# The last residual addition moves from a closing stage into the last tiles of the final layer

### Which function is being tuned?

```python
def _L1_ffn_ref(x, Wqkv, q_scale, k_scale, Wo, ln_g, ln_b, W1, b1, W2, b2):
    for i in range(DEPTH):                      # DEPTH = 6
        x = attn_layer(shift_tokens(x), Wqkv[i], q_scale[i], k_scale[i], Wo[i]) + x
        x = ffn_layer(shift_tokens(x), ln_g[i], ln_b[i], W1[i], b1[i], W2[i], b2[i]) + x
    return x
...
x = x + _L0_xattn_ref(_layernorm(x, axis=-1), ctx_2048, ...)
x = x + _L0_ffn_ref(_layernorm(x, axis=-1), ...)
x = x + _L1_xattn_ref(ctx_2048, _layernorm(x, axis=-1), mask_BxS2_ik0, L1_xattn_b)
x = x + _L1_ffn_ref(_layernorm(x, axis=-1), ...)
return x
```

### What does the change do?

`finish` is gone. The synchronizing engine loads all of `x_kept` in one transfer over the memory of the projection weights `wq_hi`, after the last tile's `v_mix` and after the last projection. VectorE adds it with 256 columns at a time: directly behind the third last `ffn` step (number 93 of 0 to 95) it adds the 14 tiles whose result is ready, and behind the last two steps one tile each. Six stores follow, of four, four, four, two, one and one tiles, each when its tiles are added.

```diff
-def local_layers(nc, mem, w):
+def local_layers(nc, mem, w, out):
...
+        kept = wq_hi[:].bitcast(F32).rearrange("p c n -> p (c n)")[:, 0:NT * D]
...
             @block.sync
...
                         sp.dma_start(xs[0:1, n % 2, P:D], before).then_inc(arrived, 16)
+                    if (kind, n) == ("v_mix", TILES - 1):
+                        sp.wait_ge(chunk_full, 6 * TILES)
+                        sp.dma_start(kept, w["x_kept"]).then_inc(kept_in, 16)
+                for group in (range(0, 4), range(4, 8), range(8, 12), range(12, 14), range(14, 15), range(15, 16)):
+                    b, t = group[0] // T, group[0] % T
+                    sp.wait_ge(kept_added, group[-1] + 1)
+                    sp.dma_start(out[b, t * P:(t + len(group)) * P].rearrange("(t p) d -> p t d", p=P), x[:, group[0]:group[-1] + 1]).then_inc(stored, 16)
+                sp.wait_ge(stored, 16 * 6)
...
             @block.vector
...
                         nc.vector.tensor_tensor(x[:, n % NT], x[:, n % NT], out_bank(kind, n)[:, 0:D], ALU.add).then_inc(done, 1)
+                        if kind == "ffn" and n >= TILES - 3:
+                            dve.wait_ge(kept_in, 16)
+                            for i in range(NT - 2) if n == TILES - 3 else range(n % NT, n % NT + 1):
+                                dve.wait_ge(xf_done, TILES - NT + i + 1)
+                                nc.vector.tensor_tensor(x[:, i], x[:, i], kept[:, i * D:(i + 1) * D], ALU.add).then_inc(kept_added, 1)
...
-def finish(nc, mem, w, out):
...
-        local_layers(nc, mem, w)
-        finish(nc, mem, w, out)
+        local_layers(nc, mem, w, out)
```

More of the change, by code:

```diff
@@ L1608, in local_layers @@
                           "p_full xa_done xs_even xs_odd bn_done mv_done rstd_done xn_done xnt_full y_done yhi_done ylo_done ga_full gelu_done h_done "
-                          "f_full xf_done st_0 st_1 st_2 whi_done w_done wo_in w2_in cols_even cols_odd scale_in")
+                          "f_full xf_done st_0 st_1 st_2 whi_done w_done wo_in w2_in cols_even cols_odd scale_in kept_in kept_added stored")
         (setup, table, xt_full, xhi_done, xlo_done, chunk_full, sq_done, raw_done, cos_done, ss_max, ss_done, rot_done, add_done, pow_done, qn_done,
@@ L1612, in local_layers @@
          p_full, xa_done, xs_even, xs_odd, bn_done, mv_done, rstd_done, xn_done, xnt_full, y_done, yhi_done, ylo_done, ga_full, gelu_done, h_done,
-         f_full, xf_done, st_0, st_1, st_2, whi_done, w_done, wo_in, w2_in, cols_even, cols_odd, scale_in) = sems.all
+         f_full, xf_done, st_0, st_1, st_2, whi_done, w_done, wo_in, w2_in, cols_even, cols_odd, scale_in, kept_in, kept_added, stored) = sems.all
         stage_in, xs_in, cols_in = (st_0, st_1, st_2), (xs_even, xs_odd), (cols_even, cols_odd)
+        kept = wq_hi[:].bitcast(F32).rearrange("p c n -> p (c n)")[:, 0:NT * D]
         mask = stage[:, 0, 0:3 * P].rearrange("p (k q) -> p k q", k=3)
@@ L2141, in _ @@
                 dve.wait_ge(xf_done, TILES)
-        clear(nc, sems.all)
-def finish(nc, mem, w, out):
[L2147 to L2167, removed]
         clear(nc, sems.all)
```

### Where does the old version spend its time?

One profiled execution on the slowest core, in us unless ns is written; L12 is line 12 of the kernel. 1 busy time (PEld: TensorE's weight loads), 2 busy tenths in 40 slices (PEclk: granted clock), 3 DMA queues, 4 the chain that ended last, 5 costly groups with the idle time before them and its releaser, 6 DMA issues. The chain is left out here.

```text
span 4188.8 us, 87847 instructions
## 1 busy us (share of the span) xinstructions
PE 3849.4 (92%) x34540; PEld 3147.2 (75%) x34540; DVE 2599.9 (62%) x4911; ACT 2061.3 (49%) x3777; POOL 1897.0 (45%) x1668
## 2 busy tenths in 40 slices
PE   8886997499975999999999999999999999999996
PEld 4564554499964788788888888888888888888885
DVE  4465553644445766776667766776667766776663
ACT  2332554122233555565556555665555655665552
POOL 0011221000014665666666665666666665665651
PEclk9986876699956999999999999999999999999998
DMA  2000000100002100211002100211002100211001
GB/s 89 1 1 12 1 1 22 31 21 21 1 16 62 40 23 22 59 43 31 23 20 68 40 24 24 57 42 31 23 20 69 45 19 23 58 47 26 23 20 54
DMA packets 102005, 131.44 MB, mean 31 GB/s; under 512 B 27839, under 2 KB 73186, under 8 KB 101602
## 3 DMA queue, kind: packets, MB, share of 16 engines
q1 hardware_dynamic: 101602, 125.86, 10.8%
HBM read 63.62 MB, written 4.19 MB: 16 GB/s over the span
## 5 line engine op out<-in xcount | busy, mean ns | idle before, releaser
L2032 POOL TENSOR_TENSOR l_norm<-l_norm,l_minus_half 128x16 f32<-128x16 f32 x192 | 601.8, 3134 | 41.6 <-DVE l_norm L2081 30.5
L1813 PE MATMUL psum<-l_wq_hi,l_xT_hi 128*128 128x512 f32 x1152 | 510.5, 443 | 16.1 <-DVE l_xT_lo L2063 14.0
L2023 POOL TENSOR_TENSOR l_rot<-l_raw,l_turn 128x256 f32<-128x256 f32 x384 | 285.5, 743 | 521.5 <-ACT l_raw L1954 496.6
L2029 POOL TENSOR_TENSOR l_qr<-l_qr,l_rot 128x512 f32<-128x512 f32 x384 | 501.3, 1311 | 44.2 <-DVE l_qr L2072 23.1
L1815 PE MATMUL psum<-l_wq_hi,l_xT_lo 128*128 128x512 f32 x1152 | 457.9, 398 | 0.0
L1814 PE MATMUL psum<-l_wq_lo,l_xT_hi 128*128 128x512 f32 x1152 | 456.9, 397 | 0.0
L1977 ACT COPY l_probT<-psum 128x512 f32<-128x512 f32 x384 | 221.0, 589 | 438.0 <-PE psum L1856 437.9
L1953 ACT ACTIVATE l_sq<-psum 128x512 f32<-128x512 f32 x384 | 229.5, 598 | 301.2 <-PE psum L1815 289.4
L1886 PE MATMUL psum<-l_wo,l_oT 128*128 128x256 f32 x1536 | 347.1, 379 | 0.8 <-ACT l_oT L1982 0.8
L1905 PE MATMUL psum<-l_y_hi,l_w_hi 128*128 128x256 f32 x1056 | 316.7, 300 | 25.9 <-DVE l_h L2139 25.9
L1886 PEld LDWEIGHTS psum<-l_wo,l_oT 128*128 128x128 f32 x1536 | 291.3, 190 | 44.5 <-ACT l_oT L1982 1.0
(11 more groups left out here) (295 smaller groups left out, 9286.0 us busy)
## 6 DMA issues: line engine op xcount, KB each, us to landing
l_v_even<-l_v_odd SPq DMA_DIRECT2D x168, 264.0 KB, 3.7
l_stage<-L_ffn_Wqkv SPq DMA_DIRECT2D x72, 256.0 KB, 3.1
ex_w<-L_ffn_w SPq DMA_DIRECT2D x16, 512.0 KB, 4.7
l_wo<-L_ffn_Wo SPq DMA_DIRECT2D x6, 1024.0 KB, 5.4
l_xs<-x_all SPq DMA_DIRECT2D x96, 64.0 KB
l_xs<-x_all SPq DMA_DIRECT2D x96, 63.5 KB
xa_wkv<-L_xattn_Wkv SPq DMA_DIRECT2D x2, 2048.0 KB, 14.4
l_stage<-L_ffn_W SPq DMA_DIRECT2D x12, 341.0 KB, 4.3
```

Of the source, the lines that this page charges most:

```text
L1813: nc.tensor.matmul(dst, xT_tile(xT_hi, d, t), wq_hi[:, d, cut], start=(d == 0), stop=False)
L2023: nc.gpsimd.tensor_tensor(r3[:, :, 0:HALF], q3[:, :, HALF:DH], sn[:, :, 0:HALF].to_broadcast([P, 8, HALF]), ALU.mult)
L2029: nc.gpsimd.tensor_tensor(qr[:, n % 4], qr[:, n % 4], rot[:, n % 2], ALU.add).then_inc(add_done, 1)
L2032: nc.gpsimd.tensor_tensor(norm[:, n % 4], norm[:, n % 4], minus_half[:], ALU.pow).then_inc(pow_done, 1)
```

### How fast was the old version?

| | us |
|---|---|
| median of 3 runs | 4190.73 |
| the profiled execution's own time | 4190.5 |
| its span | 4188.8 |
| TensorE busy | 3849.4 (92% of the span) |
| VectorE busy | 2599.9 (62%) |
| ScalarE busy | 2061.3 (49%) |
| GpSimd busy | 1897.0 (45%) |

### Did it help?

The edit saved 0.62% of the run time.

The changed kernel takes 4163.88 us (median of 4 runs, 4161.12 to 4165.90) against 4190.06 us before (4 runs, 4186.88 to 4193.18): ratio 0.9938, 95% interval 0.9925 to 0.9950, so 26 us less. The forecast was 4171.5 us with a range of 4166 to 4177. The profiled execution after took 4163.14 us with a span of 4161.4 us, against 4190.5 and 4188.8.

A forecast was written before the change was run, and what follows sets the result against it. It saw the closing stage's chain of waits as the bound, 25 us behind the last feed-forward step. 4163.84 + 1.3 + 0.43 + about 2.7 + about 1.3 gave 4169.6, 19 us under 4188.8: 4190.7 becomes 4171.5 us, range 4166 to 4177.

The forecast's parts named there:

- The direction: Whole kernel: faster by over 0.2%, chance 0.96; within 0.2%, 0.03; slower, 0.01.
- the hidden load: Behind tile 95's copy: one 2 MB load starts near 4107, lands by 4123 after 15.6 us, ahead of first use at 4149.54.
- the stores beneath compute: Last pair of tiles: most stores of the result run beneath TensorE's work, leaving about 2.7 us for a last 128 KB store.
- The delay from the 14 additions: Last pair: 14 VectorE additions take 5 to 6 us, first product about 4 us late, TensorE's last block about 1.3 us later.
- The end: Behind 4163.84 + 1.3: last addition 0.43 us, 128 KB store about 2.7, closing about 1.3, giving 4169.6.
- That step 93 would be reached at the same moment after the copy: Before the last pair: copy at 4105.70 and additions from 4149.54 us, both taken unchanged from the old trace.
- That everything ahead of the last tiles would keep its times: All earlier stages: old trace's times kept, last copy into the value buffer at 4105.70 us; no shift in the sum.
- The strongest opposite case: Last tiles: 2 MB load delays their small transfers by over 19 us, about 4195 us; chance of slower 0.01.

### Why the prediction had the mechanism right and the size short

**The main cause** of the gain is the 25 us behind the last feed-forward step, of which 3.4 are left: in three traces of each kernel this stretch took 24.9 to 25.3 us before and 3.4 to 3.5 after. With the load alone moved early, 10.8 us stay behind the last feed-forward step instead of 25.0. With all of the change except that the 16 additions stand behind the last step, 10.1 stay. So the early load saved 14.2 us, and hiding 14 of the additions and most of the stores under the last pair saved another 6.7. The 0.7 between the two is a net figure: without the barrier and the separate stage the first store is issued 1.37 us behind the last feed-forward addition instead of 2.48, but the six stores then take 0.4 us longer to the end than the four did. Counted from the copy of tile 95 into the value buffer, the last transfer ahead of the changed code, to the end of the span, it is 82.7 to 83.3 us before and 60.8 us after, about 22.2 us less. The direction, the hidden load and the stores beneath compute came out as forecast.

**The size** was forecast as 19 us (4171.5 us) and measured as 26 (4163.88 us), outside the range of 4166 to 4177. The step that failed most is one that the sum put at nothing without a reason: it took the times of everything ahead of the last tiles over from a single trace. That is 6.1 of the 8.2 us by which the sum missed the span of the first traces (27.4 us measured, 19.2 in the sum); two terms that were sized too long are the other 2.1, and alone they would have left the time inside the range.

- *The delay from the 14 additions: TensorE's last block of matmuls was to start about 1.3 us later.* This term, which was given without a working, was mis-sized: the block started 0.2 us later relative to the feed-forward addition of step 93. The 14 additions took 4.78 us, not 5 to 6, and the first product came 3.1 us late, not 4. TensorE writes its results for the products into four PSUM banks in turn, so it met the late first product only at its fifth block, with 0.2 us of waiting, and the products had caught up by the last. With the additions moved to the end the stretch from step 93's addition to the last one took 14.30 us instead of 14.51, the same 0.2. That is 1.1 us of the miss. The Trainium skill, page "VectorE: DVE Perf Modes", section on the TRN2 errata, gives a float32 `tensor_tensor` (N + 151)/0.96 ns, measured there at 512 and 2048 columns, which makes an estimated 424 ns for 256. The trace agrees: one addition takes 420 to 430 ns. Back to back they start every (4.78 - 0.42)/13 = 0.335 us, and that spacing was the price here.
- *The end: 0.43 us for the last addition, about 2.7 us for a 128 KB store and about 1.3 us of closing.* Also mis-sized: the 128 KB store landed in 1.7 us, and about 1.2 us followed. The 2.7 were scaled down from 4.6 us, the median of four 512 KB stores that were issued one behind another and took 3.0 to 5.5 us. The last store went out alone; where two 128 KB stores followed others directly, with all additions at the end, their median was 3.0. From the end of the last feed-forward addition to the end of the span it was 3.4 us instead of 4.4: 1.0 us of the miss. The Trainium skill, page "DMA: Bandwidth & Descriptors", section "Anatomy of one DMA", fits GpSimd-issued transfers with a fixed 2.0 us plus a term by size; this store, issued from the SyncE queue and so not of that kind, took less than the fixed part in all.
- *That step 93 would be reached at the same moment after the copy.* It was reached 42.46 us behind the copy for tile 95, not 43.42: 1.0 us of the miss. In this stretch the granted clock went to 0.50 (1.2 GHz) while TensorE waited and came back later in the kernel before than in the changed one, as the last section shows.
- *That everything ahead of the last tiles would keep its times.* It did on average, but not in the trace: the copy for tile 95 came at 4100.59 us instead of 4105.70, 5.1 us of the miss. The runs do not show this to be an effect of the change. The kernel before reached that point at 4105.70, 4110.52 and 4106.08 us in three traces, the changed one at 4100.59, 4107.43 and 4111.88. The second stage began earlier in three of the four traces without the closing stage (335.3 to 335.4 us) than in all four with it (338.8 to 339.4), so a part of the change in that is not excluded, but no lasting gain shows: over all runs the median is 4188.8 us for the kernel before (32 runs) and 4167.5 for the changed one (10 runs), 21.3 us less and no more than the 22.2 that the end explains.

Part of this is luck. The first four runs of the changed kernel took 4161.12 to 4165.90 us, 26 us less than the kernel before; five later ones took 4167.43 to 4170.65, 19 us less (median 4169.71, ratio 0.9952, 0.9938 to 0.9966), and would have lain inside the range. The forecast of the mean was better than its first test, but its range left too little for a start that differs by up to 11 us between traces of one kernel. Why whole sets of runs start earlier or later is open.

The strongest opposite case, that the 2 MB load holds up the small transfers of the last tiles, did not happen: it landed in 9.5 us, where the sum allowed 15.6, about 2 us ahead of the next transfer (4111.3 and 4113.55), and that transfer was issued 12.96 us behind the copy for tile 95, against 12.97 before.

### What carries over to other kernels?

Read the stretch behind the last compute step as a sum of its own. A chain of load, wait, add and store at the end was paid in full here (25 us), and a load into memory that is no longer used cost nothing, since it landed before the next transfer was issued. Additions on an engine that another engine leads by a few buffers can cost far less than their duration: here 4.78 us of them cost 0.2. Count the buffers of lead on the engine that sets the end before adding the delay to the sum. When a change at the end is a few tenths of a per cent, compare the stretch from the last event ahead of the changed code to the end in several traces, and repeat the runs at another time: the unchanged start moved by up to 11 us here, half as much as the gain.

### What did the runs show of the hardware?

Identical code in the first stages gives spans that differ by several us. In the stretch from 340 to 720 us the changed kernel's first trace shows a mean granted clock of 0.77 and 325.80 us of busy TensorE, its second trace 0.75 and 333.12 us. Already at 16 us the executions part in two courses: from 16 to 18 us TensorE starts six matmuls in the changed kernel's first trace and eleven in that of the kernel before (and eleven in the changed kernel's third trace), although the granted clock column reads 1.00 in each, so that column alone does not show why.

The level of the clock around the last pair also moved. Windows of the kernel before, then of the kernel after (length, busy us and instructions of PE, PEld, DVE, ACT, POOL, then granted clock, DMA share, GB/s):

```profile
4138.00:4139.00 1.00, 0.10 (x1) 0.00 (x0) 0.00 (x0) 0.00 (x0) 0.00 (x0) 1.00 0.08 22
...
4141.00:4142.00 1.00, 0.00 (x0) 0.00 (x0) 0.47 (x2) 0.00 (x0) 0.00 (x0) 0.75 0.00 0
...
4147.00:4148.00 1.00, 1.00 (x4) 0.82 (x3) 0.01 (x1) 0.00 (x0) 0.00 (x0) 0.50 0.00 0
4148.00:4149.00 1.00, 1.00 (x5) 0.83 (x5) 0.00 (x0) 0.00 (x0) 0.00 (x0) 0.83 0.00 0
```

```profile
4133.00:4134.00 1.00, 0.03 (x1) 0.00 (x0) 0.00 (x0) 0.00 (x0) 0.00 (x0) 1.00 0.07 22
...
4137.00:4138.00 1.00, 0.00 (x0) 0.00 (x0) 0.63 (x4) 0.00 (x0) 0.55 (x1) 0.91 0.00 0
...
4141.00:4142.00 1.00, 1.00 (x6) 0.89 (x5) 0.69 (x1) 0.21 (x1) 0.00 (x0) 0.89 0.00 0
```

TensorE stops at about 4138.1 before and 4133.0 after; the clock falls to half speed 3 and 5 us later and comes back at 4148 and 4141, so that about 7 us and 3 us run at 1.2 GHz. The block of matmuls of step 93 lies in this stretch, wholly or in part; first before, then after:

```profile
4144.37 4.72 PE L1915 MATMUL psum<-l_w,l_h 128*128 128x256 f32 x12
```

```profile
4139.30 3.71 PE L1924 MATMUL psum<-l_w,l_h 128*128 128x256 f32 x12
```

It took 4.72 us before and 3.71 after, so that step 93 came 1.0 us sooner. In all three traces of the changed kernel step 93's addition starts 42.4 to 42.5 us behind the copy, in the three of the kernel before 43.0 to 43.4, and in the two other variants 43.8 to 44.0. The stretch at half clock is the short one, about 3 us, in all three traces of the changed kernel and the long one, about 7 us, in the other five. Whether the change has a part in that 0.6 to 1 us is open; with the additions at the end the code up to step 93 is that of the changed kernel, and it shows 43.8.
